# Feed-forward filler in the last two slots, four tiles of w2 kept in SBUF, and a second product in three steps

### What is the reference?

```python
# per batch row: T = 2048, D = 1024, 16 heads of 64
xn = layernorm(layernorm(x)) * ln_g + ln_b
w  = sigmoid(xn @ Wx @ Ww + bw);  k = xn @ Wk;  v = xn @ Wv;  r = sigmoid(xn @ Wr)
for t in range(T):                       # per head
    state = (1 - w[t])[:, None] * state + k[t][:, None] * v[t][None, :]
    y[t] = r[t] @ state
x = x + layernorm(y @ Wo)
h = layernorm(layernorm(x)) * ln_gamma + ln_beta
w1 = (fc1_q - 128) * scales1             # 1024 x 4096, int32 codes, a scale per 128 rows
w2 = (fc2_q - 128) * scales2             # 4096 x 1024
f = silu(h @ w1 + fc1_bias) @ w2 + fc2_bias
x = x + layernorm(layernorm(x) + 0.5 * f)
```

### What was edited?

Eight F blocks instead of four stand in the slots: F0 to F3 in slot 14, at its last four filler places, and F4 to F7 in slot 15. For this the feed-forward input of group 0 is transposed in four pieces in slot 12 (before: in one in slot 14) and normalised by VectorE in slot 13 (before: at the end of slot 14), and the first load of w1 is issued behind the slot's key transpose instead of ahead of it. Four of the 16 early tiles of w2 (two converted in slot 12, two in slot 14) are written by VectorE to where the second product reads them, with no store and no load; the other loads of w2 are three instead of four. The first four outputs of group 0's second product are computed in three steps: all four over tiles 0 to 15, then over 16 to 23, then over 24 to 31. The SiLU's results and the buffers are laid out anew for this.

```diff
@@ schedule @@
-NF = 4
-for _i in range(NF):
-    FILL[NCH - 1][3 + _i] = [("F", _i)]
+NFE, NF = 4, 8
+F2PARTS = ((0, 16), (16, 24), (24, 32))
+for _i in range(NFE):
+    FILL[NCH - 2][4 + _i] = [("F", _i)]
+for _i in range(NFE, NF):
+    FILL[NCH - 1][3 + _i - NFE] = [("F", _i)]
...
-                    (2, 3, 4, 2, 3, 2, 3, 2) if _s < NCH - 1 else (2, 3, 2, 3, 0, 1)))
+                    (2, 3, 4, 2, 3, 2, 3, 2) if _s < NCH - 1 else (2, 3, 4, 2, 3, 4)))
...
+HOME = (DQ[12][0], DQ[12][1], DQ[14][0], DQ[14][1])
+NHOME = len(HOME)
+W2K = {t: k for k, t in enumerate(HOME + tuple(t for t in range(32, NDQ) if t not in HOME))}
+STORED = [t for t in range(NDQ) if t not in HOME]
@@ layout @@
-    fh = sb("fh", [128, 32 * 512], BF16)
+    fhl = sb("fhl", [128, 32 * 512], BF16)
...
+    w2h = sb("w2h", [128, NHOME * D], BF16)
...
-    fw2 = sb("fw2", [128, 32 * D], BF16)
+    fw2 = sb("fw2", [128, (32 - NHOME) * D], BF16)
...
+    def fh(n):
+        p = n + 24 if n < NFE else n - NFE if n < 28 else n
+        return fhl[:, 512 * p:512 * (p + 1)]
+
+    def w2t(k):
+        if k < NHOME:
+            return w2h[:, D * k:D * (k + 1)]
+        return fw2[:, D * (k - NHOME):D * (k - NHOME + 1)]
@@ sync_prog @@
-            if s == 13:
-                e.wait_ge(s_mm["K"], 32)
-                w1_load(e, 0)
             if s == 14:
                 e.wait_ge(s_mm["R"], 32)
-                e.wait_ge(s_mm["V"], 28)
-                e.wait_ge(d_n[0], 16 * 2)
-                e.wait_ge(d_n[1], 16 * 2)
-                fx_load(e, 0)
...
                 k_transpose(e, s)
...
+            if s == 12:
+                fx_piece(e, 0)
+                fx_piece(e, 1)
+            if s == 13:
+                e.wait_ge(s_mm["K"], 32)
+                w1_load(e, 0)
...
+            if s == 12:
+                fx_piece(e, 2)
+                fx_piece(e, 3)
@@ dq_store @@
-        dst = w1_d if t < 32 else w2_d
         e.wait_ge(s_dq, t + 1)
-        e.dma_start(out=dst[:, D * (t % 32):D * (t % 32 + 1)],
-                    in_=dqw[t % 2][:, :]).then_inc(d_dqw[t % 2], 16)
+        if t in STORED:
+            dst, k = (w1_d, t) if t < 32 else (w2_d, W2K[t])
+            b = STORED.index(t) % 2
+            e.dma_start(out=dst[:, D * k:D * (k + 1)],
+                        in_=dqw[b][:, :]).then_inc(d_dqw[b], 16)
...
+    def fx_piece(e, c):
+        if c == 0:
+            e.wait_ge(s_xn, NCH)
+        e.wait_ge(d_n[c % 2], 16 * (c // 2 + 1))
+        e.dma_start_transpose(
+            out=fxn2[0][:, :].rearrange("q (k t) -> q k t", k=KSL)[:, :, 128 * c:128 * (c + 1)],
+            in_=xn2_d[128 * c:128 * (c + 1), :]).then_inc(d_fp, 16)
@@ sync_ffn @@
-        for b in range(4):
-            e.dma_start(out=fw2[:, 4096 * b:4096 * (b + 1)],
+        for b in range(NHOME // 4, 4):
+            e.dma_start(out=fw2[:, 4096 * b - NHOME * D:4096 * (b + 1) - NHOME * D],
                         in_=w2_d[:, 4096 * b:4096 * (b + 1)]).then_inc(d_w2[b], 16)
@@ tensor_ffn @@
+                for k0, k1 in F2PARTS:
+                    for i in range(4):
+                        tensor_f2(e, i, k0, k1)
+            for i in range(4 if g == 0 else 8 * g, 8 * g + 8):
+                if i >= 4:
+                    e.wait_ge(s_t, i - 3)
+                tensor_f2(e, i, 0, 32)
+
+    def tensor_f2(e, i, k0, k1):
+        g, j, hf = i // 8, i // 2 % 4, i % 2
+        for k in range(k0, k1):
+            if i % 8 == 0:
+                e.wait_ge(s_silu, 32 * g + k + 1)
+            if i == 0 and NHOME <= k < NQ2E and k % 4 == 0:
+                e.wait_ge(d_w2[k // 4], 16)
+            if i == 0 and k >= NQ2E:
+                e.wait_ge(s_dq, NDQ + k - NQ2E + 1)
+            ins = e.matmul(pb[i % 4], fh(k)[:, 128 * j:128 * (j + 1)],
+                           w2t(k)[:, 512 * hf:512 * (hf + 1)],
+                           start=(k == 0), stop=(k == 31), skip_group_check=True)
+        if k1 == 32:
+            ins.then_inc(s_f2, 1)
@@ vector_dequant @@
-        if t >= 2:
-            e.wait_ge(d_dqw[b], 16 * (t // 2))
+        if t in STORED:
+            n = STORED.index(t)
+            dst = dqw[n % 2][:, :]
+            if n >= 2:
+                e.wait_ge(d_dqw[n % 2], 16 * (n // 2))
+        else:
+            dst = w2t(W2K[t])
+            e.wait_ge(s_mm["V"], 24 if W2K[t] < 2 else 28)
@@ vector_slot @@
+        if s == NCH - 3:
+            vector_fx(e, 0)
         dequant(4 if s < 13 else 2)
         if s + 1 < NCH:
             vector_state(e, s)
         dequant(4)
-        if s == NCH - 2:
-            vector_fx(e, 0)
@@ scalar_block @@
             if idx == 0:
                 e.wait_ge(d_c0, 16)
+            if idx == NFE:
                 e.wait_ge(s_S, NCH - 1)
                 e.wait_ge(s_PV, 2 * NCH - 2)
```

More of the change, by code:

```diff
@@ L176, in build @@
     rt0 = sb("rt0", [128, KSL, 128], BF16)
-    at[0] += 4 * D
     eend = at[0]
@@ L213, in build @@
     wsa = [sb(f"wsa{i}", [128, D], F32) for i in range(NRA)]
-    assert at[0] <= eend
+    assert at[0] <= hbase + 28672
     at[0] = qbase
@@ L225, in build @@
     assert at[0] == hbase
-    fh = sb("fh", [128, 32 * 512], BF16)
-    assert at[0] <= xbase
-    at[0] = xbase
+    assert hbase + 24 * D >= eend
+    fhl = sb("fhl", [128, 32 * 512], BF16)
+    assert at[0] == xbase
+    w2h = sb("w2h", [128, NHOME * D], BF16)
+    assert at[0] == dbase
     fxn2 = [sb("fxn20", [128, KSL * 512], BF16)]
-    assert at[0] == dbase
-    fw2 = sb("fw2", [128, 32 * D], BF16)
+    fw2 = sb("fw2", [128, (32 - NHOME) * D], BF16)
     fu = [sb("fu0", [128, D], F32)]
@@ L296, in build @@
     d_b2 = sem("d_b2")
+    d_fp = sem("d_fp")
     d_fx = [sem(f"d_fx{i}") for i in range(2)]
@@ L456, in dq_load @@
         else:
-            src = q2[128 * (t - 32):128 * (t - 31), :]
+            src = q2[128 * W2K[t]:128 * (W2K[t] + 1), :]
         e.dma_start(out=dqi[t % 3][:, :], in_=src).then_inc(d_dqi[t % 3], 16)
     def dq_store(e, t):
-        dst = w1_d if t < 32 else w2_d
         e.wait_ge(s_dq, t + 1)
-        e.dma_start(out=dst[:, D * (t % 32):D * (t % 32 + 1)],
-                    in_=dqw[t % 2][:, :]).then_inc(d_dqw[t % 2], 16)
+        if t in STORED:
[3 more added lines that the diff above has]
+                        in_=dqw[b][:, :]).then_inc(d_dqw[b], 16)
         if t + 3 < NDQ:
             dq_load(e, t + 3)
+    def fx_piece(e, c):
[5 more added lines that the diff above has]
+            in_=xn2_d[128 * c:128 * (c + 1), :]).then_inc(d_fp, 16)
     def fx_load(e, g):
@@ L496, in sync_ffn @@
         for t in range(2):
-            e.wait_ge(d_dqw[t], 16 * NDQ // 2)
-        for b in range(4):
-            e.dma_start(out=fw2[:, 4096 * b:4096 * (b + 1)],
+            e.wait_ge(d_dqw[t], 16 * len(STORED) // 2)
+        for b in range(NHOME // 4, 4):
+            e.dma_start(out=fw2[:, 4096 * b - NHOME * D:4096 * (b + 1) - NHOME * D],
                         in_=w2_d[:, 4096 * b:4096 * (b + 1)]).then_inc(d_w2[b], 16)
@@ L605, in bank_free @@
         if blk not in PREV:
-            e.wait_ge(s_Sa, blk[1] // 2 - 1)
+            e.wait_ge(s_Sa, blk[1] // 2 - 1 if blk[0] == "Z" else NCH - 1)
+            if blk == ("F", NF - 1):
+                e.wait_ge(s_silu, NFE + 1)
         elif PREV[blk]:
@@ L971, in vector_dequant @@
     def vector_dequant(e, t):
-        b = t % 2
         if t == 0:
@@ L975, in vector_dequant @@
         e.wait_ge(d_dqi[t % 3], 16 * (t // 3 + 1))
-        if t >= 2:
-            e.wait_ge(d_dqw[b], 16 * (t // 2))
+        if t in STORED:
[6 more added lines that the diff above has]
+            e.wait_ge(s_mm["V"], 24 if W2K[t] < 2 else 28)
         scl = sc1[:, D * (t // 8):D * (t // 8 + 1)] if t < 32 else sc2[:, :]
-        e.scalar_tensor_tensor(out=dqw[b][:, :], in0=dqi[t % 3][:, :], scalar=-128.0, op0=ALU.add,
+        e.scalar_tensor_tensor(out=dst, in0=dqi[t % 3][:, :], scalar=-128.0, op0=ALU.add,
                                in1=scl, op1=ALU.mult).then_inc(s_dq, 1)
@@ L987, in vector_dequant2 @@
             for b in range(2):
-                e.wait_ge(d_dqw[b], 16 * NDQ // 2)
-        e.scalar_tensor_tensor(out=fw2[:, D * k:D * (k + 1)], in0=q2i[m % NQ2][:, :],
+                e.wait_ge(d_dqw[b], 16 * len(STORED) // 2)
+        e.scalar_tensor_tensor(out=w2t(k), in0=q2i[m % NQ2][:, :],
                                scalar=-128.0, op0=ALU.add, in1=sc2[:, :],
@@ L1030, in vector_slot @@
         dequant(4)
-        if s == NCH - 2:
-            vector_fx(e, 0)
     def vector_fx(e, g):
-        e.wait_ge(d_fx[g % 2], 16 * (g // 2 + 1))
+        if g == 0:
+            e.wait_ge(d_fp, 64)
+        else:
+            e.wait_ge(d_fx[g % 2], 16 if g < 3 else 32)
         for k in range(KSL):
@@ L1100, in scalar_block @@
             e.wait_ge(s_f1, idx + 1)
-            e.activation(out=fh[:, 512 * idx:512 * (idx + 1)], in_=bank, func=AF.Silu,
+            e.activation(out=fh(idx), in_=bank, func=AF.Silu,
                          bias=b1col[:, idx:idx + 1]).then_inc(s_silu, 1)
```

(2 more changed lines are left out.)

### What did one profiled run look like?

One profiled execution on the slowest core, in us unless ns is written; L12 is line 12 of the kernel. 1 busy time (PEld: TensorE's weight loads), 2 busy tenths in 40 slices (PEclk: granted clock), 3 DMA queues, 4 the chain that ended last, 5 costly groups with the idle time before them and its releaser, 6 DMA issues.

```text
span 889.3 us, 16585 instructions; the slowest of 8 cores (882.5 to 889.3 us)
## 1 busy us (share of the span) xinstructions
PE 836.7 (94%) x5432; PEld 434.2 (49%) x5432; DVE 419.3 (47%) x768; ACT 360.9 (41%) x604; POOL 274.6 (31%) x309
## 2 busy tenths in 40 slices
PE   2999869999999999997899999999999999999996
PEld 2646435666666666653344444444444444444442
DVE  5313569888888888877642452002320023200133
ACT  3338545757575757574344011440114310143101
POOL 2446614344444443323200263200432004320041
PEclk9999989999999999998899999999999999999998
DMA  8999988777877777799999821400213002110011
GB/s 272 334 299 300 242 160 213 206 213 211 226 217 227 206 179 216 242 291 262 308 297 336 243 95 48 94 1 1 95 48 95 1 1 95 48 48 1 1 72 47
DMA packets 84158, 144.26 MB, mean 162 GB/s; under 512 B 48458, under 2 KB 48714, under 8 KB 82924
## 3 DMA queue, kind: packets, MB, share of 16 engines
q1 hardware_dynamic: 84012, 143.07, 55.8%
q0 software_dynamic: 64, 0.13, 0.1%
HBM read 98.75 MB, written 33.69 MB: 149 GB/s over the span
## 4 chain that ended last, share of the span: by engine, by line
PE 70%; DMA 18%; DVE 4%; issue 2%; SPq 2%; POOL 1%; ACT 1%; DVEq 0%; POOLq 0%; ACTq 0%
PE pb L806 24%; PE up L774 12%; PE pb L660 9%; PE pb L639 7%; PE op L774 6%; DMA dqi<-q 6%; PE pb L625 5%; DMA w_d<-dqw 2%; PE tb L639 2%; DMA xn_fm<-xn_tm 2%; DMA khtm<-kt 2%; DMA wsb<-WxT 2%; DMA wsb<-Wr 2%; PE up L674 1%; DMA wsa<-Wk 1%
## 5 line engine op out<-in xcount | busy, mean ns | idle before, releaser
L806 PE MATMUL pb<-fw,fh 128*128 128x512 bf16 x1024 | 221.9, 379 | 1.7 <-DVE fw L989 1.7
L806 PEld LDWEIGHTS pb<-fw,fh 128*128 128x128 bf16 x1024 | 100.2, 98 | 122.8 <-issue 2.4
L774 PE MATMUL up<-fxn,fw 128*128 128x512 bf16 x664 | 150.4, 379 | 0.0
L1051 DVE SCALAR_TENSOR_TENSOR ft<-pb,ft 128x512 f32<-128x512 f32 x32 | 22.1, 691 | 235.7 <-PE pb L806 231.6
L774 PEld LDWEIGHTS up<-fxn,fw 128*128 128x128 bf16 x664 | 64.9, 98 | 78.5 <-issue 0.4
L1210 ACT ACTIVATE fh<-up,colt 128x512 bf16<-128x512 f32 x83 | 57.0, 687 | 100.9 <-PE up L774 100.9
L1226 ACT ACTIVATE fo<-ft,rs 128x1024 f32<-128x1024 f32 (+1 forms) x17 | 20.1, 1188 | 183.5 <-POOL rs L1345 183.5
L1335 POOL TENSOR_SCALAR rs<-mv 128x1 f32<-128x1 f32 x16 | 3.6, 227 | 239.3 <-DVE mv L1061 239.2
L774 PE MATMUL op<-fxn,fw 128*128 128x512 bf16 x328 | 77.5, 379 | 0.0
L1313 POOL TENSOR_TENSOR m3c<-mv,nhalf 128x2 f32<-128x2 f32 x16 | 24.8, 1552 | 127.5 <-DVE mv L968 127.5
L979 DVE SCALAR_TENSOR_TENSOR dqw<-dqi,sc 128x1024 bf16<-128x1024 int32 x48 | 57.4, 1220 | 11.6 <-DMA w_d<-dqw 11.6
(11 more groups left out here) (118 smaller groups left out, 1133.7 us busy)
## 6 DMA issues: line engine op xcount, KB each, us to landing
dqi<-q SPq DMA_DIRECT2D x58, 512.0 KB, 6.6
w_d<-dqw SPq DMA_DIRECT2D x48, 256.0 KB, 5.1
xr<-x SPq DMA_DIRECT2D x16, 512.0 KB, 6.3
u_d<-xr SPq DMA_DIRECT2D x16, 512.0 KB, 8.2
fw<-w_d SPq DMA_DIRECT2D x4, 2048.0 KB, 13.0
fu<-u_d SPq DMA_DIRECT2D x16, 512.0 KB, 4.3
out<-fo SPq DMA_DIRECT2D x15, 512.0 KB, 2.9
xb<-x SPq DMA_DIRECT2D x14, 512.0 KB, 6.7
```

The costliest lines, as they stand in the source:

```text
L774: ins = e.matmul(bank, fw1[:, c0:c0 + 128], fx[:, 512 * k:512 * (k + 1)], start=(k == 0), stop=(k == KSL - 1), skip_group_check=True)
L806: ins = e.matmul(pb[i % 4], fh[:, 512 * k + 128 * j:512 * k + 128 * (j + 1)], fw2[:, D * k + 512 * hf:D * k + 512 * (hf + 1)], start=(k == ...
L1051: e.scalar_tensor_tensor(out=tl, in0=pb[i % 4], scalar=0.5, op0=ALU.mult, in1=tl, op1=ALU.add).then_inc(s_t, 1)
```

### What were the times without the change?

| | |
|---|---|
| Time, median of 3 runs | 893.65 us (893.11 to 895.72) |
| The profiled execution's own time | 890.85 us |
| Its span on the slowest core | 889.3 us |
| Busy: TensorE (PE), VectorE (DVE), ScalarE (ACT), GpSimd (POOL) | 836.7, 419.3, 360.9, 274.6 us |
| Idle of PE before the second product (line 806), released by line 989 | 1.7 us |
| DMA traffic | 144.26 MB |

### What did the forecast say?

TensorE, taking its work in order, was treated as the bound, with idle time and low clock in the last two slots. 6.9 + 3 + 1.7 - 1 = 10.6 us less gave 883.0 us, range 877.5 to 889.0.

### What happened to the run time?

Run time went down by 1.5%.

The changed kernel took 879.06 us (median of 4 runs, 877.45 to 880.54) against 893.38 us before (4 runs beside it, 892.05 to 895.72). The ratio is 0.9845, with a 95% interval of 0.9821 to 0.9869: 14.3 us less. The profiled execution took 877.45 us; its slowest core has a span of 875.9 us.

What follows compares the result with a forecast made beforehand.

Steps and rivals of the forecast that it cites:

- The fillers cost 6.9 us in the feed-forward phase: Feed-forward phase: four filler blocks leave it, 32 matmuls at 0.217 us each back to back, saving 6.9 us.
- The fillers fit into 8.7 us of idle time and cost the slots nothing: Slot 14: fillers stand behind score and state products, where TensorE waits, and fit into 8.7 us idle at no cost.
- Clock and waits give back 2 us net in the slots: Last two slots: clock gives back about 3 us, table changes and later scores take about 1 us.
- VectorE's normalisation ahead of slot 15's scores: Slot 14: VectorE loses the feed-forward input's normalisation, so slot 15 starts its scores sooner; no size of its own.
- VectorE loses its waits for a store in slot 14: Slot 14: VectorE's store waits go (9.0 us in three waits, 385 to 505 us); slot 15's wait stays.
- The clock gives back about 3 us: Last two slots: about 3 us back, of about 3.9 us estimated lost to the low clock.
- The second product's wait of 1.7 us goes: Second product: last tile asked for 15.6 us further in and 2 MB less traffic, so its 1.7 us wait goes.
- More table changes on ScalarE and later scores, 1 us: Counted against the gain: more changes of ScalarE's function table and later scores, about 1 us.
- The way to a slower kernel: Slots 14 and 15: w1's first 2 MB land some 10 us late, fillers block TensorE; about 897 us, slower 0.05.
- the forecast's sum for all idle time, clock loss and wait gone: Last two slots and second product: 8.7 + 3.9 + 1.7 = 14.3 us, were all three to go.

### Why the prediction's time held, and where its sum did not

The forecast was 883.0 us (877.5 to 889.0), 10.6 us less; the kernel took 879.06 us against 893.38 us before. Direction and range held; the sum was 3.7 us short, and its terms were right and wrong in this way. Times of slots and products are means of the eight cores, where no core is named.

**The main cause.** TensorE does its work up to the second product 12.5 us sooner (120.3 to 107.8 us from the start of slot 13), and the second product's first outputs in three steps, with 2 MB of DMA traffic gone, let that time reach the end. With the four outputs computed whole again, and everything else as in the change, the kernel took 0.9973 of the time before instead of 0.9845: slots and first product kept their gain to 0.1 us, and the second product lost 13.2 us to tiles that had not come. The last tile comes behind DMA engines that are full (busy share 0.99 from 450 to 480 us) and moved by only 3.5 us on the slowest core, while TensorE's start moved by 13.8 us.

**The fillers cost 6.9 us in the feed-forward phase: right.** The first product of group 0 went from 51.86 to 44.95 us.

**The fillers fit into 8.7 us of idle time and cost the slots nothing: this step failed.** Of these 8.7 us only 5.1 lie in slot 14 (405 to 415 us), where the fillers went; the other 3.7 lie in slot 15. Four blocks are 6.9 us of work, and slot 14 grew by 3.9 us. The sum did not show it, since slot 15 gave back more than was forecast.

**Clock and waits give back 2 us net in the slots (3 less 1 for table changes and later scores): right in kind, too small.** Slot 15 shrank by 9.1 us with its own four blocks unchanged in number, so the two slots together became 5.2 us shorter, not 2. On the slowest core five items make up 9.1 of slot 15's 9.3 us: the attention output at the high clock (1.8), no wait for the first scores (1.9), the second filler at the high clock (1.6), no wait ahead of the third filler (2.2), and that filler at the high clock (1.6). Before, the attention output, the first scores and the third filler stood so on that core:

```profile
413.19 5.42 PE L625 MATMUL pb<-wO,yfm 128*128 128x512 bf16 x16
...
426.47 0.31 PE L691 MATMUL up<-rtil,ktil 64*64 64x64 bf16 x8 [1.85 <-DVE rtil L910]
...
433.83 3.54 PE L774 MATMUL pb<-fxn,fw 128*128 128x512 bf16 x8 [2.21 <-DVE xr L954]
```

Slot 15's part was mis-sized because the cause of the last two items was not seen at all: the fillers there stand in other banks. Before, the third filler waited 2.2 us for VectorE's reading of the attention output. With the old banks alone put back, slot 15 took 20.9 us instead of 17.3 and the ratio was 0.9883 instead of 0.9845. One cause that was named, VectorE's normalisation ahead of slot 15's scores, is real and gives 2.5 us in slot 15 (19.3 to 21.9 us with it put back, in the kernel without slot 14's fillers). The other, that VectorE loses its waits for a store in slot 14, does not hold as it was put: on the slowest core these waits are 2.9 us in slot 14 before and after, and it is slot 15's wait of 2.5 us, which was to stay, that is gone. With all tiles stored slot 15 still took 17.5 us; slots 13 and 14 became 3.5 us longer together.

**The clock gives back about 3 us: near in size, in part from other blocks.** On the slowest core the attention output in slot 15 went from 5.42 to 3.62 us, the second filler from 3.50 to 1.90 us and the third from 3.54 to 1.90 us, 5.0 us in all. The forecast counted the second filler, which was slow on only two of the eight cores, and of the third, which was slow on all of them, only the first 1.2 us, up to 435 us. And only the attention output needs the fillers of slot 14: without these the clock fell to 0.50 in slot 14 again, and had recovered before slot 15's fillers. The Trainium skill, on the page "TensorE: Matmul & The Clock Gate" (section "Wait — 56ns, not 53.3ns?"), gives 426.7 ns from one matmul of 512 columns to the next at the low level and 215.7 ns at the high one; the blocks of eight, 3.50 and 1.90 us, agree with that. An estimate from that page's figures, seven such steps and the length of one matmul in the run with whole outputs (0.58 and 0.38 us), is 3.57 and 1.89 us.

**The second product's wait of 1.7 us goes: the wait went, the gain did not come.** The steps ask for the last tile 15.6 us further in, which was enough for TensorE's 13.8 us earlier start, and no core waits for a tile any more. What was not looked at is the next thing behind the tiles: the bias is loaded after the last one, GpSimd adds it, VectorE reads the first output, and only then is the bank free for the fifth output. On the slowest core this wait is 2.2 us. Over the eight cores the old wait was 0.8 us on average and the new one is 0.6; the second product became 0.4 us shorter, not 1.7. What the steps are worth is not the wait of before but the wait that would come once TensorE is earlier: 13.2 us in the second product with the fillers, 8.0 us without them. The 2 MB of traffic that four tiles of w2 no longer cause were taken to be part of that 1.7 us too; with these tiles stored and loaded again the kernel lost 9.8 us.

**More table changes on ScalarE and later scores, 1 us: mostly not seen.** Two loads came to slot 14, of 1.28 us each, and on the slowest core TensorE waited for neither. Slot 14's first scores began 11.9 us into the slot instead of 11.7, and 12.7 instead of 11.7 on the slowest core. The Trainium skill, on the page "ScalarE: Activation LUTs" (section "What ACT_TABLE_LOAD costs"), gives 1283 ns for the load, which the trace shows, and some 2.66 us for a whole switch, which it does not. The changed kernel's timeline has a SiLU, the load and the next exponential (start, duration):

```profile
415.58 0.69 ACT L1147 ACTIVATE fhl<-pb,colt 128x512 bf16<-128x512 f32 x1 [1.52 <-PE pb L805]
...
416.28 1.28 ACT L1194 ACT_TABLE_LOAD   x1
...
417.58 0.77 ACT L1194 ACTIVATE Eb<-up 128x324 bf16<-128x324 f32 x2
```

From the SiLU's end at 416.27 to the exponential's start at 417.58 are 1.31 us; the measurement decides.

**The way to a slower kernel (the first part of w1 late, some 897 us) did not come.** On the slowest core the first filler began at 404.05 us, behind the scores, with no wait of its own.

The four parts do not add up. Each taken out of the change alone costs, by the ratios, 3.4 us (fillers of slot 14), 11.4 (steps), 9.8 (home tiles) and 3.4 (banks): 28 us for a gain of 14.3. Each cost was measured with the other three in place. The fillers are worth 0.5 us without the steps, within the measurement's uncertainty.

That the time fell into the range is in part luck: the slots gave 3.2 us more than forecast, by the banks above all, and the second product 1.3 us less. It is chance, too, that the measured 14.3 us equal the forecast's sum for all idle time, clock loss and wait gone: of the 8.7 us of idle time 1.8 are left, and a new wait stands in the second product.

### What carries over to other kernels?

When work is moved ahead on the engine that bounds a kernel, look for the next thing that it will run into: set the landing time of its data beside the new time at which it asks for them, not beside the old wait. A wait of 1.7 us in the old trace said nothing of the 9.4 us that TensorE waited once it came 13 us earlier and still computed each output whole; ordering the product by the arrival of its tiles was worth more than the filler that made it necessary. And check which bank a filler stands in: one that waits for another engine's reading brings its own idle time and, on seven of eight cores here, a slow block behind it.

### What did the runs show of the hardware?

- Equal waits did not always have equal effects on the clock. With the old banks put back, TensorE waited 2.2 to 2.4 us ahead of slot 15's third filler on all eight cores; on seven the block behind it took 2.49 to 3.51 us (granted clock 0.81 over 5 us on the slowest), on one 1.89. On that slowest core a wait of 2.4 us earlier in the same run, ahead of slot 14's scores and first filler, left the clock at 1.00 and the filler at 1.89 us. In the changed kernel a wait of 1.8 us in slot 14 was followed by a block of 1.90 us on the slowest core, and of 3.02 and 2.87 us on two others.
- One matmul at a time with gaps of 0.7 to 2.1 us brought the granted clock to 0.58 over 10 us, and the 28 matmuls of the output behind them took 7.80 instead of 6.21 us.
- Storing and loading 2 MB more, 144 MB of traffic instead of 142, cost 9.8 us: 3.5 in slots 13 and 14 and 5.5 in the second product, on DMA engines whose busy share was 0.95 to 1.04 from 450 to 510 us on the slowest core. At the 311 to 328 GB/s that the kernels with and without the change move from 450 to 480 us, 2 MB are an estimated 6 to 7 us of transfer.
